# Bias tables and one-hot rows of 128 rows, in place of 64, in a mixture-of-experts stage

### Which function is being tuned?

```
z = layernorm(x) * ln_g + ln_b
for g in range(G):                      # 4 groups
    iw = topk_gate(z @ wg_inner[g], 2, 8)
    moe = 0
    for e in range(E):                  # 8 experts of a group, 32 in all
        h = relu(z @ W1[g, e] + b1[g, e])            # 128 -> 512
        moe += iw[:, e:e+1] * (h @ W2[g, e] + b2[g, e])  # 512 -> 128
    y = layernorm(z + moe, gln_g[g], gln_b[g])
    out += gw[:, g:g+1] * y             # gw: top 2 of the 4 groups
```

### Which lines change?

The two bias tables (`b1t`, `b2t`) and the one-hot columns (`sel`) are allocated with 128 rows instead of 64. GpSimd sets rows 64 to 127 of all three to zero, once, before the blocks. The five bias matmuls of each block then multiply 128 rows by 128 columns instead of 64 by 128. Nothing else of their operands changes, and all that writes the tables still writes 64 rows.

```diff
--- before.py
+++ after.py
@@ -1226,10 +1226,10 @@
         nbi = sb("nbi", [NEXP, 2, P], I32)
         nb = sb("nb", [NEXP, P], F16)
         edge = sb("edge", [2 * NEXP, 2, NOV], F16)
-        sel = sb("sel", [2 * NEXP, 2, NBW], F16)
+        sel = sb("sel", [P, 2, NBW], F16)
         ids = sb("ids", [1, NOV], I32)
-        b1t = sb("b1t", [2 * NEXP, FH], F16)
-        b2t = sb("b2t", [2 * NEXP, P], F16)
+        b1t = sb("b1t", [P, FH], F16)
+        b2t = sb("b2t", [P, P], F16)
         gstats = sb("gstats", [P, NT, 2, 6])
         gmv = sb("gmv", [P, NT, 2, 2])
         gvar = sb("gvar", [P, NT, 2])
@@ -1404,6 +1404,9 @@
             pool.memset(before[:, :], 1.0).then_inc(squares, 1)
             pool.memset(upto[:, :, :], 1.0).then_inc(squares, 1)
             pool.wait_ge(squares, 3)
+            for t in (sel[2 * NEXP:, :, :], b1t[2 * NEXP:, :], b2t[2 * NEXP:, :]):
+                pool.memset(t, 0.0).then_inc(squares, 1)
+            pool.wait_ge(squares, 6)
             for h in range(NH):
                 root(mv2_done, mv2, var, var2_done, rstd2_done, 1, h)
 
@@ -1474,7 +1477,7 @@
                                    start=True, stop=True)
                 mm.then_inc(logits, 1)
 
-            pe.wait_ge(squares, 6)
+            pe.wait_ge(squares, 9)
             pe.wait_ge(picked_done, NH)
             for i in range(NT):
                 mm = pe.matmul(pC[0:NEXP, 0:P], picked[:, i, :], ones[:, :], start=i == 0, stop=i == NT - 1)
@@ -1532,7 +1535,7 @@
                 pe.transpose(half_bank(b)[:, 1, :], zg[:, b % RING, 1, :], ident16[:, :]).then_inc(zg_turned, 1)
 
             def chosen_by(b, rows):
-                return sel[:, rows, b:b + 1].to_broadcast([2 * NEXP, P])
+                return sel[:, rows, b:b + 1].to_broadcast([P, P])
 
             def weights(b, k, cut):
                 return ew[:, b, k, cut] if b < NEXP else over[:, (b - NEXP) % SLOTS, k * FH + cut.start:k * FH + cut.stop]
@@ -1593,8 +1596,8 @@
                 nc.scalar.activation(hi, f, ACT.Copy, scale=FSCALE).then_inc(chunk_high, 1)
 
             nc.scalar.copy(ident16[:, :], ident[:, :]).then_inc(tables_in, 1)
-            nc.scalar.activation(b1t[:, :], b1f[:, :], ACT.Copy, scale=FSCALE).then_inc(tables_in, 1)
-            nc.scalar.activation(b2t[:, :], b2f[:, :], ACT.Copy, scale=FSCALE).then_inc(tables_in, 1)
+            nc.scalar.activation(b1t[0:2 * NEXP, :], b1f[:, :], ACT.Copy, scale=FSCALE).then_inc(tables_in, 1)
+            nc.scalar.activation(b2t[0:2 * NEXP, :], b2f[:, :], ACT.Copy, scale=FSCALE).then_inc(tables_in, 1)
             for u in range(2):
                 nc.scalar.copy(sel[u * NEXP:(u + 1) * NEXP, 0, 0:NEXP],
                                ident[u * NEXP:(u + 1) * NEXP, u * NEXP:(u + 1) * NEXP]).then_inc(tables_in, 1)
@@ -1739,12 +1742,12 @@
             nc.vector.tensor_scalar(base[:, :], iotab[:, 0:NEXP], float(P), None, ALU.mult)
             nc.vector.tensor_scalar(shift[:, :], iotab[0:1, 0:NEXP], float(-P), float(P * (NEXP - 1)), ALU.mult, ALU.add)\
                 .then_inc(iota_done, 1)
-            dve.wait_ge(squares, 6)
+            dve.wait_ge(squares, 9)
             nc.vector.tensor_scalar(upto[:, 2, :], upto[:, 0, :], float(P), None, ALU.mult)
             dve.wait_ge(tables_in, 5)
-            nc.vector.scalar_tensor_tensor(out=b1t[NEXP:, :], in0=b1f[NEXP:, :], scalar=FSCALE, in1=b1t[NEXP:, :],
+            nc.vector.scalar_tensor_tensor(out=b1t[NEXP:2 * NEXP, :], in0=b1f[NEXP:, :], scalar=FSCALE, in1=b1t[NEXP:2 * NEXP, :],
                                            op0=ALU.mult, op1=ALU.subtract).then_inc(tables, 1)
-            nc.vector.scalar_tensor_tensor(out=b2t[NEXP:, :], in0=b2f[NEXP:, :], scalar=FSCALE, in1=b2t[NEXP:, :],
+            nc.vector.scalar_tensor_tensor(out=b2t[NEXP:2 * NEXP, :], in0=b2f[NEXP:, :], scalar=FSCALE, in1=b2t[NEXP:2 * NEXP, :],
                                            op0=ALU.mult, op1=ALU.subtract).then_inc(tables, 1)
 
             for k in range(2):
@@ -1872,14 +1875,14 @@
                 ins = nc.vector.tensor_tensor(edge[:, k, :], iotab[0:2 * NEXP, 0:NOV], pE[:, k, :], ALU.is_ge)
             ins.then_inc(edge_done, 1)
             dve.wait_ge(edge_done, 1)
-            nc.vector.tensor_tensor(sel[:, 0, NEXP:NBLK], edge[:, 0, :], edge[:, 1, :], ALU.subtract).then_inc(onehot_done, 1)
+            nc.vector.tensor_tensor(sel[0:2 * NEXP, 0, NEXP:NBLK], edge[:, 0, :], edge[:, 1, :], ALU.subtract).then_inc(onehot_done, 1)
             dve.wait_ge(listed, 1)
             nc.vector.tensor_copy(tokens[:, :], pT[:, 0:NBW]).then_inc(tokens_done, 1)
             dve.wait_ge(named, 1)
             nc.vector.tensor_scalar(ids[:, :], pI, float(NEXP - 1), None, ALU.min)\
                 .then_inc(ids_done, 1)
             dve.wait_ge(onehot_done, 1)
-            nc.vector.tensor_scalar(sel[:, 1, 0:NBLK], sel[:, 0, 0:NBLK], FSCALE, None, ALU.mult).then_inc(onehot_done, 1)
+            nc.vector.tensor_scalar(sel[0:2 * NEXP, 1, 0:NBLK], sel[0:2 * NEXP, 0, 0:NBLK], FSCALE, None, ALU.mult).then_inc(onehot_done, 1)
             for h in range(NH):
                 dve.wait_ge(share_done, h + 1)
                 for s in range(2):
```

### What does the profiler show before the change?

How to read it: one execution, slowest core, us unless ns; L and a number is a source line. 1 busy time by engine, 2 the same in 40 slices (tenths; PEclk the granted TensorE clock), 3 DMA queues, 4 the chain that set the end, 5 groups by cost and what they waited for, 6 DMA issues and landing times. The chain is left out here.

```text
span 1429.6 us, 67177 instructions; the slowest of 8 cores (1344.3 to 1429.6 us)
## 1 busy us (share of the span) xinstructions
PE 1176.0 (82%) x27736; PEld 1023.4 (72%) x27736; DVE 974.2 (68%) x5403; ACT 694.5 (49%) x3653; POOL 184.0 (13%) x374
## 2 busy tenths in 40 slices
PE   5577766488888999979999999999832999999960
PEld 4577656477777899979999999999821666666630
DVE  6688865589867788878888888888868332233325
ACT  4688755466645555545555555555521332222210
POOL 5244300000000000000000000000021222222136
PEclk9899977799999999999999999999955555555555
DMA  8200000233300000000000000000021211231111
GB/s 184 53 7 7 4 3 2 77 95 102 87 4 3 4 5 5 5 3 5 5 5 5 5 5 5 5 5 5 4 61 43 77 52 31 31 31 31 27 36 42
DMA packets 48379, 41.51 MB, mean 29 GB/s; under 512 B 5501, under 2 KB 41350, under 8 KB 48012
## 3 DMA queue, kind: packets, MB, share of 16 engines
q1 hardware_dynamic: 45117, 31.25, 8.3%
q0 software_dynamic: 2944, 5.82, 3.0%
HBM read 31.60 MB, written 5.45 MB: 26 GB/s over the span
## 5 line engine op out<-in xcount | busy, mean ns | idle before, releaser
L779 PE MATMUL zX<-hist,room 128*128 128x64 f16 x5376 | 239.8, 194 | 57.7 <-DVE hist L986 42.7
L779 PEld LDWEIGHTS zX<-hist,room 128*128 128x128 f16 x5376 | 189.4, 98 | 85.0 <-DVE hist L986 79.3
L779 PE MATMUL zY<-hist,room 128*128 128x64 f16 x5376 | 232.2, 194 | 0.0
L779 PEld LDWEIGHTS zY<-hist,room 128*128 128x128 f16 x5376 | 189.3, 98 | 0.0
L1900 DVE SCALAR_TENSOR_TENSOR work<-bank,work 128x512 f16<-128x512 f32 x60 | 41.5, 692 | 165.7 <-ACT work L1640 165.7
L779 PE MATMUL zZ<-hist,w 128*128 128x64 f16 x3720 | 147.5, 193 | 0.0
L779 PEld LDWEIGHTS zZ<-hist,w 128*128 128x128 f16 x3720 | 132.7, 98 | 0.0
L779 PE MATMUL zX<-room 128*128 128x64 f16 x2772 | 120.2, 194 | 9.3 <-issue 9.3
L779 PE MATMUL zZ<-RHS,bw 128*128 128x64 f16 x620 | 119.7, 193 | 2.9 <-DVE hist L995 2.9
L779 PE MATMUL zY<-room 128*128 128x64 f16 x2772 | 120.0, 194 | 2.2 <-issue 2.2
L995 DVE TENSOR_TENSOR hist<-state,hist 128x64 f16<-128x64 f32 x599 | 112.7, 219 | 0.5
(11 more groups left out here) (290 smaller groups left out, 3145.9 us busy)
## 6 DMA issues: line engine op xcount, KB each, us to landing
stage<-in_L_ffn_W SPq DMA_DIRECT2D x32, 512.0 KB, 4.0
yrows<-work SPq DMA_DIRECT2D x60, 64.0 KB, 1.5
own<-x SPq DMA_DIRECT2D x115, 4.0 KB
room<-in_rows SPq DMA_DIRECT2D x2, 800.0 KB
room<-in_rows SPq DMA_DIRECT2D x4, 384.0 KB
stage<-in_L_attn_W SPq DMA_DIRECT2D x2, 512.0 KB, 8.9
stage<-in_L_attn_U SPq DMA_DIRECT2D x1, 1024.0 KB, 9.9
work<-zrows,tokens POOLq DMA_INDIRECT x60
```

Source lines behind the costliest of these rows:

```text
L779: return pe.matmul(out, weights, moving, start=start, stop=stop, skip_group_check=True)
```

### How long did it take before?

| | |
|---|---|
| time, median of 3 runs | 1436.31 us (1433.99 to 1446.48) |
| profiled execution, its own time | 1431.32 us |
| its span, slowest core (core 3) | 1429.6 us |
| spans of cores 0 to 7 | 1387.5, 1354.2, 1344.3, 1429.6, 1418.2, 1351.1, 1366.0, 1379.5 us |
| mean granted TensorE clock of cores 0 to 7 | 0.874, 0.906, 0.914, 0.836, 0.848, 0.914, 0.902, 0.897 |
| core 3 busy: PE, PEld, DVE, ACT, POOL | 1176.0, 1023.4, 974.2, 694.5, 184.0 us |

### What was predicted before the run?

TensorE was taken to bound the 60 blocks: 1436 less 66 us of holes gives 1370. With full clock sooner, 1.9 us a block gives about 1295, and a late slowest core 1312 us, between 1282 and 1372.

### What happened to the run time?

Faster: a run takes 7.0% less time than it did.

| | before | after |
|---|---|---|
| time, median of 3 runs | 1436.31 us (1433.99 to 1446.48) | 1343.04 us (1331.43 to 1366.33) |
| ratio | | 0.930, 95% interval 0.914 to 0.946 |
| profiled execution, its span | 1431.32, 1429.6 us (core 3) | 1347.9, 1341.2 us (core 1) |
| spans of the 8 cores | 1344.3 to 1429.6 us | 1314.3 to 1341.2 us |
| mean granted clock of the 8 cores | 0.836 to 0.914 | 0.909 to 0.916 |

The kernel is 7% faster; the medians of all runs are 93 us apart. Not only the slowest core moved: the cores have drawn together, from 85 us apart to 27.

A forecast was written before the change was run, and what follows sets the result against it.

The forecast's parts named there:

- the two gains: In the 60 blocks: holes around bias matmuls gone, 66 us; full clock granted sooner, bringing 1370 us to 1312 us.
- rule for the holes: In TensorE's bias matmuls: each change of row count costs 0.11 us, in and out, 1.1 us a block.
- block at full clock: Per block without holes: estimated 1.9 us, 0.85 less than core 2's, no longer TensorE's alone.
- the sum without the clock: On the slowest core's path: 66 us of holes off 60 blocks, 1436 - 66 = 1370 us.
- The pieces added up for it: VectorE's work in a block: 0.69 us low half, 0.69 copied weight, about 0.3 eviction.
- the 17 us that the prediction had added: Slowest of eight cores comes to full clock later than the best: 1312 us expected instead of about 1295.
- Its 1295 us for a core at full clock: Best core's time: 50 us under core 2's 1344, from blocks 0.85 us shorter.
- The rival: One-hot operand or table change makes the hole, which stays: about 1444 us; no own chance, within 1% got 0.05.

### Why was the prediction right, and where two of its steps missed?

The prediction was 1312 us, between 1282 and 1372; measured were 1343.04 us, against 1436.31 before. The direction and the two gains that it named, the holes and the clock, were right. Its rule for the holes was too wide, and its block at full clock left out a term.

**The main cause.** TensorE set the pace of the 60 blocks on the slowest core. Each of the five bias matmuls of a block, 64 rows among matmuls of 128, held it up for about 0.11 us before and 0.11 us after. With only these matmuls put back to 64 rows, tables and zeroing as in the new kernel, four runs took 1392 to 1455 us, and no run of the new kernel over 1366; with 96 rows the time was 1340 us, as with 128 (1343). The gain has two parts. At half clock and at full, a block loses 1.1 us of holes (a cut of `up`, four matmuls, went from 0.65 to 0.43 us at half clock). And without the holes every core comes to full clock at the start of the blocks (core 1 in about 2.5 us), where the slowest core before stayed at 0.50 to their end.

What each is worth can be read from four kernels, with two things changed in turn: the holes, and the tokens that the empty rows of the blocks gather. With the holes kept and the clock raised by 70 matmuls of no use right before the blocks, the time was 1381 us. The kernel before, beside it, took 1419 to 1468, so raising the clock is worth 38 to 87 us; the scatter of that kernel allows no single figure. With the empty rows sent to different tokens as well it was 1356 us. Without holes, and with these gathers, it was 1295 us, so the holes at full clock cost 61 us (60 blocks of 2.77 less 1.73 us are 62). These two were measured on different chips; on one chip the same core at full clock ended at 1337 us with holes and at 1275 without, 62 us apart. And without holes but with the old gathers, as in the new kernel, it was 1339 to 1343: the gathers take back 44 to 48 us.

**Point by point.** That TensorE bounds the blocks and that the holes are 0.22 us for each bias matmul: right. That the sum without the clock is 1436 - 66 = 1370 us: the clock brought the time under it. That TensorE without holes is granted the full clock sooner: right, on all 8 cores, by 1124 us. That the zeroing costs 1 or 2 us at most: right, 1.2 us of GpSimd, in a stretch where it waits.

**"Each change of row count costs 0.11 us": wrong as a rule.** Matmuls of 96 rows among those of 128 cost nothing. What costs is going between 64 rows and 128; fewer than 64 were not tried. At full clock the next start comes 0.06 us after a matmul of 96 rows and 0.16 us after one of 64, where like matmuls are 0.056 us apart. The Trainium skill, in TensorEngine Tiling (Array Packing), section Key Properties, says that changing the tiling mode drains TensorE. The Trainium skill, on the same page in the section Available Configurations, has the rows tiled by 64 or by 32. The two runs fit that, but that a plain matmul of 64 rows is run in such a mode is an inference; no trace names the mode.

**The other step that missed: the block at full clock.** The prediction took 1.9 us a block at full clock, bounded by VectorE. It was 2.08 us between 1150 and 1200 us and 3.8 us between 1200 and 1250 (core 1), and VectorE was not the bound: it was busy 28 and 19 of 50 us. The pieces added up for it do not fall in one block: of the 60 blocks 28 have the copied weight and 32 others the eviction by VectorE, for which the rows that it names show no time. What bound the block was a term that the sum did not have, the gathers of the blocks' tokens. More than half of the rows of the blocks are empty and all gather the same row 0. At the old pace the slowest core hid this (9.7 us of waits); at the new one core 1 waits 92 us in 50 blocks, with the DMA engines at a share of 0.97 and 36 GB/s. With the empty rows sent to different tokens, same bytes, the kernel took 1294.9 us, the gathers' queue went from 7.4% to 1.8% of the engines, and a block took 1.73 us on core 3, TensorE alone, and 1.87 on the slowest core.

So the term that was put at nothing measures 44 to 48 us, more than the miss of 31. The rest was covered by the 17 us that the prediction had added for a core that comes late to full clock, which the slowest core did not need. Its 1295 us for a core at full clock is what the kernel took without the row-0 gathers, but that is in part luck: with the block at 1.73 and not 1.9 us, the holes take 62 us off the best core and not 50.

The rows that could have warned were there. In the kernel before, core 7 at full clock waited 31.7 us for gathers in 23 blocks, with the DMA engines at a share of 0.87 and 41 GB/s between 1200 and 1250 us.

**The rival** (the hole belongs to the one-hot operand or to the change of table) would have kept the time at 1444 us. It falls with the 96-row run, which has the same operands and tables.

**What stays open.** Why some cores of the kernel with holes get the full clock 20 us into the blocks, some after more than 200 us and one never is not settled. The runs show only that cores without holes got it within some 10 us of their first block, and that a core with holes that had lost it after a wait of 0.81 us did not get it back. Whether the slow gathers come from one address or from one small region of HBM was not tried.

### What carries over to other kernels?

A short matmul of 64 rows between ones of 128 costs its two borders, 0.22 us here, twice the time of a like matmul at half clock (0.107 us). Padding its operands with zeros to 96 or 128 rows took the borders away and cost 1.2 us of GpSimd once. Look at start-to-start times, not at busy shares: the page had PE at 100% in a stretch where a quarter of the time was holes. And before counting on a faster engine, look for what runs ahead of it with little to spare, padding above all: a gather whose unused entries all named the same row took four times the DMA time of one whose entries were spread, and 44 us of the kernel.

### What did the runs show of the hardware that was not expected?

- 96 rows among 128 cost nothing, 64 among 128 cost 0.11 us at each border, and this at half clock. At full clock a cut of `up` with 64 rows took 0.43 us in four matmuls (1237.39 less 1236.96 on core 3 of the run with the raised clock) against 0.22 without, so the border is about as long at either clock.
- Gathers of mostly one row, on 8 cores at once: 7.4% of 16 engines' span for the 2944 packets of the queue, which also brings the results back: 0.074 x 16 x 1341.2 / 2944 = 0.54 us a packet. With the empty rows spread over the tokens: 0.018 x 16 x 1294.4 / 2944 = 0.13 us. Before, at the slower pace, 0.030 x 16 x 1429.6 / 2944 = 0.23 us.
- On core 3 of the run with the raised clock the granted clock fell to half 2 to 3 us after a wait of 0.81 us and, with 1.1 us of holes in each block, did not come back before the blocks ended (0.50 from 1244 us on). Core 2 of the same run kept the full clock through a wait of 1.03 us. Without holes, core 1 of the new kernel dropped at 1210.8 us, after waits of 2.06 and 0.71 us, and was at full again at 1214.1.
